# Three of eight input products on GpSimd, B in three bf16 parts, and dt spread through HBM in a fused Mamba-and-convolution kernel

## Chip, cores and metric

The kernel runs on the 8 cores of one Trainium2 chip, each with 4 of the 32 images (32 channels, 56 x 56). The cores do not talk to each other. The metric is the device time in microseconds of the slowest core.

## What is computed

Four blocks follow each other, each a residual on a normalised input. The change lies almost wholly in the second one.

```python
x = x + conv_rank4(_gn(x))          # L0: 3x3 convolutions, rank-4 mixing
x = x + mamba_block(_gn(x))         # L1
x = x + depthwise_5x5(_gn(x))       # L2
x = x + spatial_scans(_gn(x))       # L3: four passes of a line recurrence

# L1, for x1 and for a channel-shuffled x2 (two branches), L = 3136 steps:
u  = silu(causal_conv(W_in_x @ x)); z = W_in_z @ x
dt = softplus(W_dt @ (W_x_dt @ u) + b_dt)
B, C = W_x_B @ u, W_x_C @ u         # 16 states each
h[d,n] = exp(dt[d] * A[d,n]) * h[d,n] + (dt[d] * u[d]) * B[n]
y[d]   = sum_n h[d,n] * C[n]
out    = W_p @ ln(W_out @ (y + u*D) * silu(z) + skip)
```

## The kernel before

**Tiling.** The sequence of one image has 3136 steps, cut into 7 pieces of T = 448. A core has 4 images, so there are J = 28 chunks; chunk j is piece j // 4 of image j % 4. Both branches are held at once. The states are 64 channels x 16 states x 2 branches, and they are laid out as 8 units (`UNITS_M`) per chunk: a unit is [128 partitions, 2, 448]: 4 states x 32 channels on the partitions, two channel groups beside each other. A global unit number `gu` is 8 j + u.

**One unit** takes these steps. TensorE multiplies a selection matrix `sel` with the rows of B to spread four state rows over 128 partitions into the one PSUM bank `BK` (`spread_b`, L762, fp32). VectorE multiplies that by dt*u into an input slot `DB` (`times_b`, L996, 896 elements a partition). ScalarE puts the carried state in the slot's first column (`put_in`, L893) and makes exp(dt*A) in a PSUM pair (`decay`, L907, two instructions). VectorE runs the recurrence (`scan`, L1010). GpSimd multiplies the states by C (`times_c`, L656), and TensorE sums the states of two units (`add_states`, L776).

**Once in a chunk** there are: the two projections with x (`uz`, L721, L726), the SiLUs by exp, log and exp (L828 and L968, L835, L842, L961), the projection for dt (`dt_proj`, L733) and for B and C (`bc_proj`, L740), the softplus (L850, L852, L858; a rounding on GpSimd L1049 and its rest L1055; a log L864; L1062), the sum that gives dt (`dt_sum`, L977), dt*u on GpSimd (`dtu`, L1068), the copy of B and C out of PSUM (`bc_copy`, L873), `skip_d` (L767), `gate` (L985), `out_proj` (L751) and `out_copy` (L881). dt and dt*u (`DD`) are copied from SBUF to SBUF into `DDB` so that each quarter of the partitions has all channel groups (`spread`, 16 DMAs, L697), and C goes through HBM into `CS` (`spread_c`, L676 and L685).

**Order.** Every engine runs a list that is written out by hand: for j, for u. An engine waits at a semaphore in its place in the list, with all that stands behind it. TensorE's list for unit u begins with `spread_b(gu + 2)`; that of VectorE with `times_b(gu + 1)`, then `scan(gu)`; that of ScalarE has `put_in(gu + 1)` and `decay(gu + 1)`; that of GpSimd begins with `times_c(gu - 1)`. The spread of a unit waits until VectorE has read the unit before it out of `BK`. A class `Between` puts pieces of the input norm (j % 4 == 0), of the output projection (j % 4 == 1, L1199 to L1231) and of the depthwise convolution (j % 4 >= 2, L1295) at set units. SP issues all DMAs of the stage, in the order load_xs, spread_c, spread for each j.

Around this stage stand the rank-4 convolution with its norm ahead of it (0 to 124 us) and the depthwise rest and the spatial passes behind it.

Of the kernel before, what the change touches and what calls it, by code (L numbers as in the profile page):

```python
# [450 lines left out]


def scan_programs(nc, I, M, arena, early, bank, pairs, XH, XM, ksel, beta, s_xh, s_silu, s_om, s_ab, s_bc, between):
# [96 lines left out]
    def setup_vector(v):  # L550
# [12 lines left out]
        for br in range(BR):  # L563
# [4 lines left out]
            to = w_bc[cols, :].rearrange("p (k n r) -> p k n r", k=2, r=BR)  # L568
            other = w_bc[cols, :].rearrange("p (k n r) -> p k n r", k=2, r=BR)[:, :, :, 1 - br]
            done(nc.vector.tensor_copy(to[:, :, :, br], w_x[cols, 2:].rearrange("p (k n) -> p k n", k=2)))  # L570
            done(nc.vector.memset(other, 0.0))
# [1398 lines left out]
```

## Time and profile before

| | us |
|---|---|
| median of 3 runs | 1348.17 (1346.49 to 1349.32) |
| the profiled execution, its own time | 1349.89 |
| span of its slowest core, which the profile shows | 1348.1 |
| spans of all cores | 1337.8 to 1348.1 |

| engine | busy us | share |
|---|---|---|
| PE | 1110.9 | 82% |
| DVE (VectorE) | 915.6 | 68% |
| ACT (ScalarE) | 660.5 | 49% |
| POOL (GpSimd) | 619.3 | 46% |

The shares are means over stages that are bound by different things. The profiled execution is 1.7 us above the median.

### The profile page before, as it was taken

What the parts mean: (1) busy time and instruction counts of PE and PEld (TensorE: products, weight loads), DVE (VectorE), ACT (ScalarE), POOL (GpSimd) and SP (SyncE); (2) the same over time, 40 slices, a digit from 0 to 9 for tenths busy, and PEclk for the clock granted to TensorE, in tenths of its full rate; (3) what the DMA queues carried; (4) which work ended last, traced back from release to release, by engine and by line L of the source; (5) the groups of instructions that cost most, each with busy time, mean ns of one, the idle gap of its engine ahead of it and who ended that gap; (6) DMA issues with size and microseconds to landing.
All of it is one profiled execution on the core that took longest, in us unless ns stands there. A gap on an engine that the chain in (4) does not pass through costs nothing. (4 is left out here: it accounts for less than half of the span.)

```text
span 1348.1 us, 19552 instructions; the slowest of 8 cores (1337.8 to 1348.1 us)
## 1 busy us (share of the span) xinstructions
PE 1110.9 (82%) x6909; PEld 433.1 (32%) x6909; DVE 915.6 (68%) x1018; ACT 660.5 (49%) x1486; POOL 619.3 (46%) x410
## 2 busy tenths in 40 slices
PE   0998698878777978887888787888788879999996
PEld 0443222222222222222222222222222336666664
DVE  2242489798888988898889888988888772222222
ACT  1247455455454544454455445544553319646076
POOL 4000366576566666666666566656665420000001
PEclk9989556676677667766776677667767879999998
DMA  6600565455555555455546554655554000000001
GB/s 146 127 0 24 127 137 138 116 123 123 113 122 115 127 120 119 107 129 125 121 97 142 124 118 91 148 128 118 132 112 112 0 20 3 2 3 3 2 3 49
DMA packets 46580, 123.52 MB, mean 92 GB/s; under 512 B 17656, under 2 KB 23666, under 8 KB 46226
## 3 DMA queue, kind: packets, MB, share of 16 engines
q1 hardware_dynamic: 46482, 122.27, 39.9%
q8 instruction: 54, 0.88, 0.3%
q14 instruction: 44, 0.36, 0.1%
HBM read 56.16 MB, written 3.26 MB: 44 GB/s over the span
## 5 line engine op out<-in xcount | busy, mean ns | idle before, releaser
L656 POOL TENSOR_TENSOR a_arena<-a_arena 128x896 f32<-128x896 f32 x223 | 438.4, 1966 | 334.2 <-DVE a_arena L1010 237.0
L1010 DVE TENSOR_TENSOR_SCAN a_arena<-k_pair,a_arena 128x898 f32<-128x898 f32 x224 | 451.4, 2016 | 0.2
L762 PE MATMUL k_bank<-a_BC,a_sel 32*128 32x448 f32 x448 | 313.8, 790 | 166.6 <-DVE a_arena L996 165.0
L996 DVE TENSOR_TENSOR a_arena<-k_bank,a_arena 128x896 f32<-128x896 f32 x224 | 242.8, 1084 | 103.2 <-PE k_bank L762 100.1
L907 ACT ACTIVATE k_pair<-a_arena,a_a_neg 128x448 f32<-128x448 f32 x448 | 265.8, 627 | 81.3 <-DVE a_arena L1010 80.2
L762 PEld LDWEIGHTS k_bank<-a_BC,a_sel 32*128 32x128 f32 x448 | 86.7, 240 | 367.1 <-DVE a_arena L996 244.1
L776 PE MATMUL k_bank<-a_arena,k_ksel 128*32 128x448 f32 x896 | 139.4, 702 | 2.5 <-DVE a_arena L656 2.5
L1613 POOL TENSOR_TENSOR d_OUT<-d_OUT,d_X3BC 128x896 f32<-128x896 f32 x3 | 6.3, 2088 | 238.0 <-ACT d_OUT L1747 238.0
L1620 PE MATMUL k_bank<-d_warm 128*128 128x512 bf16 x484 | 110.0, 317 | 0.0
L850 ACT ACTIVATE a_TEMPS<-k_bank,a_b_dt 128x448 f32<-128x448 f32 x28 | 17.8, 634 | 173.5 <-PE k_bank L733 173.5
L245 PE MATMUL k_bank<-a_arena 96*128 96x448 f32 x168 | 70.9, 579 | 33.3 <-DMA a_arena<-a_arena 33.3
L1295 PE MATMUL k_bank<-k_X,k_w_d 64*64 64x208 f32 (+7 forms) x414 | 90.0, 405 | 0.1
L1821 DVE TENSOR_TENSOR d_ROWS_T<-k_pair,d_ROWS_T 128x56 f32<-128x56 f32 x109 | 23.6, 216 | 86.1 <-PE k_pair L1671 86.1
L1821 DVE TENSOR_TENSOR d_COLS_T<-k_pair,d_COLS_T 128x56 f32<-128x56 f32 x109 | 23.6, 216 | 85.6 <-PE k_pair L1671 85.6
L828 ACT ACTIVATE a_TEMPS<-k_bank,a_minus_bias 128x448 f32<-128x448 f32 x56 | 35.3, 634 | 89.0 <-PE k_bank L721 72.5
L304 ACT ACTIVATE k_X<-a_XH 32x112 f32<-32x112 f32 x112 | 45.2, 404 | 61.0 <-DVE a_XH L349 58.5
L1632 PE MATMUL k_pair<-d_BIASED,d_eye 128*64 128x56 f32 x872 | 63.4, 224 | 0.9 <-ACT d_BIASED L1720 0.9
L1671 PE MATMUL k_pair<-d_COLS_T,d_wr 128*64 128x52 f32 (+1 forms) x1308 | 60.9, 228 | 0.0
L1671 PE MATMUL k_pair<-d_ROWS_T,d_wr 128*64 128x52 f32 (+1 forms) x1308 | 60.9, 228 | 0.0
L344 DVE TENSOR_TENSOR a_arena<-k_bank,a_arena 128x448 f32<-128x448 f32 x28 | 17.5, 624 | 63.2 <-PE k_bank L245 63.2
L1295 PEld LDWEIGHTS k_bank<-k_X,k_w_d 64*64 64x64 f32 (+1 forms) x414 | 42.9, 167 | 53.1 <-issue 50.3
L1049 POOL TENSOR_SCALAR a_TEMPS<-a_TEMPS 128x448 f32<-128x448 f32 x28 | 47.8, 1708 | 20.7 <-ACT a_TEMPS L858 18.1
(176 smaller groups left out, 1314.8 us busy)
## 6 DMA issues: line engine op xcount, KB each, us to landing
a_arena<-a_arena SPq DMA_DIRECT2D x448, 112.0 KB, 2.3
a_arena<-c_scratch SPq DMA_DIRECT2D x224, 224.0 KB, 5.4
a_arena<-a_XH SPq DMA_DIRECT2D x112, 56.0 KB, 2.0
a_arena<-a_arena SPq DMA_DIRECT2D x12, 232.0 KB, 12.5
a_arena<-a_arena SPq DMA_DIRECT2D x12, 174.0 KB, 15.7
a_arena<-cw_scratch SPq DMA_DIRECT2D x4, 392.0 KB, 8.1
c_scratch<-a_BC SPq DMA_DIRECT2D x28, 56.0 KB, 1.8
out<-d_OUT SPq DMA_DIRECT2D x1, 1568.0 KB, 5.2
```

Source lines behind the costliest of these rows:

```text
L245: ins = nc.tensor.matmul(CV[u % 3][:, 0:CHW], wconv[:, kw, :], stv[:, i, c * ROWS:(c + 1) * ROWS, kw:kw + W], start=(kw == 0), stop=(kw == 2))
L656: eng.tensor_tensor(HC[:, gu % 4, :, :], HS[:, gu % UNITS_M, :, 1:], CS[:, g % C_SLOTS, gu % HALF_UNITS, :].unsqueeze(1).to_broadcast([P, ...
L762: nc.tensor.matmul(BK[:, 0:T], sel[:, u, :], BC[0:STATE_ROWS, k % 2, :], start=True, stop=True).then_inc(s_bsp, 1)
L776: ins = nc.tensor.matmul(Y[C * q:C * (q + 1), 0:T], ssum[:, :], HC[:, gu % 4, q % DG, :], start=False, stop=(pair % NG == NG - 1))
L907: ins = nc.scalar.activation(decays(gu, dg), DDB[:, k % 2, br * DG + dg, 0, :], ACT.Exp, scale=a_neg[:, a:a + 1])
L996: nc.vector.tensor_tensor(DB[:, gu % DB_SLOTS, :, 1:], BK[:, 0:T].unsqueeze(1).to_broadcast([P, DG, T]), DDB[:, k % 2, br * DG:(br + 1) * ...
L1010: nc.vector.tensor_tensor_scan(h, pairs[gu % 2][:, DA_AT:DA_AT + DG * T1], b, 0.0, ALU.mult, ALU.add).then_inc(s_scan, 1)
L1049: nc.gpsimd.tensor_scalar(VV, EE, 1.0, -1.0, ALU.add, ALU.add).then_inc(s_vv, 1)
L1295: ins = nc.tensor.matmul(to[:, :, w0 * B:w1 * B], w_d[src, t, dst], rhs[:, :, (w0 + band) * B:(w1 + band) * B], start=(n == 0), stop=(n == ...
L1620: nc.tensor.matmul(IDLE[:, 0:width], warm[:, 0:P], warm[:, 0:width], start=True, stop=True)
L1632: nc.tensor.matmul(CV[n % 2][m0:m0 + HALF_M, 0:STEP], eye[:, m0:m0 + HALF_M], BIASED[:, p % 2, at:at + STEP], start=True, stop=False)
L1671: ins = nc.tensor.matmul(CV[n % 2][m0:m0 + HALF_M, lo * B:hi * B], w, buf[:, at + (lo + band) * B:at + (hi + band) * B], start=False, stop ...
```

## The change

- **B in three bf16 parts.** `w_bc` gets four groups of 32 columns: B three times, and C. Four matmuls of 32 columns write them to four quarters of `BCP`. ScalarE rounds the upper one to bf16 (`b_upper`); TensorE subtracts it from the other two (`minus_upper`, with minus the identity in bf16); ScalarE rounds the middle one (`b_middle`), TensorE subtracts that (`minus_middle`), ScalarE rounds the lower one (`b_lower`). C is copied alone (`c_copy`). `sel` is stored three times over, in bf16, and one bf16 matmul of 96 rows spreads and adds the parts.
- **Units 1, 4 and 7** (`POOL_UNITS`): ScalarE copies the spread row from `BK` to SBUF (`copy_b` into `BS`), GpSimd multiplies (`times_b` in its list). The other five stay on VectorE. The input slots go from 3 to 5.
- **dt via HBM.** `DD` has one buffer; it is stored to HBM by one DMA (`store_dd`), and 4 DMAs read it back into `DDB` in place of 16 from SBUF.
- **Orders.** The spreads run in the order 0, 1, 4, 2, 3, 7, 5, 6, set by `SPREAD_AT`. The softplus rounding goes from GpSimd (one instruction) to ScalarE (two). `dt_sum` moves from u = 7 to u = 0 of the next chunk, `dtu` to u = 1; `silu_log`, `silu_sigmoid`, `sp_log` and others move. SP's list is load_xs, store_c, spread_c twice, store_dd, spread. The norm's and the projection's second matmul is made after the logarithm, in bank 0 alone. The depthwise products of a chunk are cut into 4 parts, not 3. `U` has 3 slots, not 4.

```diff
@@ constants @@
-DB_SLOTS = 3
+DB_SLOTS = 5
+POOL_FIRST, POOL_EVERY, POOL_N = 1, 3, 3
+POOL_UNITS = tuple(POOL_FIRST + POOL_EVERY * i for i in range(POOL_N))
+POOL_AT = {(0, 2): (0, POOL_UNITS[1]), (0, 4): (0, POOL_UNITS[2]), (0, 7): (1, POOL_UNITS[0])}
+SPREAD_AT = {0: ((0, 4), (0, 2)), 1: ((0, 3),), 2: ((0, 7),), 3: ((0, 5),), 4: ((0, 6),), 6: ((1, 0),), 7: ((1, 1),)}
+SPREAD_ORDER = (0, 1, 4, 2, 3, 7, 5, 6)
...
@@ sync @@
+        def store_dd(k):
+            sp.wait_ge(s_dtu, k + 1)
+            sp.dma_start(dd_dram[k % 2], DD[:, :, :]).then_inc(s_dst, 16)
         def spread(k):
-            sp.wait_ge(s_dtu, k + 1)
+            sp.wait_ge(s_dst, 16 * (k + 1))
...
-            for q in range(QUADS):
-                for n in range(NB):
-                    sp.dma_start(DDB[DB_ * n:DB_ * (n + 1), k % 2, q, :, :],
-                                 DD[DB_ * q:DB_ * (q + 1), k % 2, :, :]).then_inc(s_rep[k % 2], 16)
+            for n in range(NB):
+                sp.dma_start(DDB[DB_ * n:DB_ * (n + 1), k % 2, :, :, :].rearrange("p q a t -> p q (a t)"),
+                             dd_dram[k % 2].rearrange("(q p) a t -> p q (a t)", p=DB_)).then_inc(s_rep[k % 2], 16)
@@ tensor @@
-            nc.tensor.matmul(BCP[0:2 * STATE_ROWS, 0:T], w_bc[:, :], U[:, k % U_SLOTS, :],
-                             start=True, stop=True).then_inc(s_bcp, 1)
+            for rows in (UPPER, C_ROWS):
+                nc.tensor.matmul(BCP[rows, 0:T], w_bc[:, rows], rhs, start=True, stop=True).then_inc(s_bcp, 1)
+            for rows in (MIDDLE, LOWER):
+                nc.tensor.matmul(BCP[rows, 0:T], w_bc[:, rows], rhs, start=True, stop=False)
+        def minus_upper(k):
+            pe.wait_ge(s_hi, k + 1)
+            less, part = minus_eye[UPPER, :], B3[UPPER, k % 2, :]
+            nc.tensor.matmul(BCP[MIDDLE, 0:T], less, part, start=False, stop=True).then_inc(s_mh, 1)
+            nc.tensor.matmul(BCP[LOWER, 0:T], less, part, start=False, stop=False).then_inc(s_mh, 1)
...
-            nc.tensor.matmul(BK[:, 0:T], sel[:, u, :], BC[0:STATE_ROWS, k % 2, :], start=True, stop=True).then_inc(s_bsp, 1)
+            nc.tensor.matmul(BK[:, 0:T], sel[:, u, :], B3[:, k % 2, :], start=True, stop=True).then_inc(s_bsp, 1)
@@ scalar @@
+        def copy_b(gu):
+            act.wait_ge(s_bsp, UNITS_M * k + SPREAD_ORDER.index(u) + 1)
+            ge(act, s_dbp, POOL_N * (k - 1) + i + 1)
+            nc.scalar.activation(BS[:, i, :], BK[:, 0:T], ACT.Copy).then_inc(s_bs, 1)
...
+                if u == 0:
+                    copy_b(gu + 4)
+                    silu_log(j + 2)
+                    silu_sigmoid(j + 2)
+                put_in(gu + 1)
+                decay(gu + 1)
+                if u == 2:
+                    copy_b(gu + 5)
+                if u == 7:
+                    copy_b(gu + 2)
                 if u == 2:
                     dt_raw(j + 2)
+                    b_upper(j + 1)
+                    c_copy(j + 1)
...
@@ vector @@
-            if gu >= GU:
+            if gu >= GU or gu % UNITS_M in POOL_UNITS:
                 return
@@ gpsimd @@
+        def times_b(gu):
+            if u == POOL_FIRST:
+                rep_loaded(pool, k)
+            pool.wait_ge(s_bs, POOL_N * k + POOL_UNITS.index(u) + 1)
+            ge(pool, s_scan, gu - DB_SLOTS + 1)
+            row = BS[:, (u - POOL_FIRST) // POOL_EVERY, :]
+            nc.gpsimd.tensor_tensor(DB[:, gu % DB_SLOTS, :, 1:], row.unsqueeze(1).to_broadcast([P, DG, T]),
+                                    DDB[:, k % 2, br * DG:(br + 1) * DG, 1, :], ALU.mult).then_inc(s_dbp, 1)
...
                 if u == 0:
                     keep(j - 1, 1)
+                if u == 1:
                     if j > 0:
                         dtu(j + 1)
-                if u == 3:
-                    sp_rounded(j + 2)
+                if u == 5:
                     sp_rest(j + 2)
-                if u == 5:
+                if u == 7:
                     log_full(j + 2)
+                if (0, u) in POOL_AT:
+                    ahead, unit = POOL_AT[0, u]
+                    times_b((j + ahead) * UNITS_M + unit)
```

## Rows read from the trace of the kernel before

**Rows 1.** Busy time by stretch: us, each engine (instructions), granted clock, DMA share, GB/s.
```profile
161.41:1071.65 910.24, 746.36 (x2480) 225.05 (x2480) 786.41 (x620) 449.85 (x972) 575.35 (x375) 0.70 0.52 119
```

**Rows 2.** VectorE's timeline, first and last scans.
```profile
161.41 2.02 DVE L1010 TENSOR_TENSOR_SCAN a_arena<-k_pair,a_arena 128x898 f32<-128x898 f32 x1
...
1067.68 3.94 DVE L1010 TENSOR_TENSOR_SCAN a_arena<-k_pair,a_arena 128x898 f32<-128x898 f32 x2
```

**Rows 3.** VectorE's groups, 200 to 1000 us: busy, mean ns | idle before, releasers.
```profile
L1010 DVE TENSOR_TENSOR_SCAN a_arena<-k_pair,a_arena 128x898 f32<-128x898 f32 x195 | 393.0, 2016 | 0.2
L996 DVE TENSOR_TENSOR a_arena<-k_bank,a_arena 128x896 f32<-128x896 f32 x195 | 211.4, 1084 | 89.7 <-PE k_bank L762 87.9 <-issue 0.5
L977 DVE SCALAR_TENSOR_TENSOR a_arena<-a_TEMPS 128x448 f32<-128x448 f32 x24 | 34.7, 1447 | 0.0
L968 DVE TENSOR_SCALAR a_TEMPS<-a_TEMPS 128x896 f32<-128x896 f32 x24 | 19.0, 792 | 0.0
...
L985 DVE TENSOR_TENSOR a_TEMPS<-k_bank,a_arena 128x448 f32<-128x448 f32 x25 | 15.6, 625 | 14.8 <-PE k_bank L776 14.8
```

**Rows 4.** Timeline of PE and VectorE, 592 to 605 us.
```profile
593.97 1.86 PE L733 MATMUL k_bank<-a_arena,a_w_dtp 128*128 128x448 f32 x2
...
595.77 1.86 PE L762 MATMUL k_bank<-a_BC,a_sel 32*128 32x448 f32 x2
...
597.55 1.76 PE L740 MATMUL k_bank<-a_arena,a_w_bc 128*64 128x448 f32 x2
597.66 1.09 DVE L996 TENSOR_TENSOR a_arena<-k_bank,a_arena 128x896 f32<-128x896 f32 x1 [0.99 <-PE k_bank L762]
...
598.67 2.02 DVE L1010 TENSOR_TENSOR_SCAN a_arena<-k_pair,a_arena 128x898 f32<-128x898 f32 x1
...
603.57 1.01 PE L762 MATMUL k_bank<-a_BC,a_sel 32*128 32x448 f32 x2
...
604.52 0.96 PE L776 MATMUL k_bank<-a_arena,k_ksel 128*32 128x448 f32 x8
```

**Rows 5.** Short stretches, columns as in rows 1.
```profile
602.00:604.00 2.00, 2.00 (x6) 0.84 (x5) 2.00 (x2) 2.00 (x5) 1.74 (x2) 1.00 0.23 57
...
616.00:618.00 2.00, 0.00 (x0) 0.00 (x0) 2.00 (x6) 0.00 (x0) 1.85 (x1) 0.80 0.00 0
```

**Rows 6.** GpSimd's groups, 200 to 1000 us.
```profile
L656 POOL TENSOR_TENSOR a_arena<-a_arena 128x896 f32<-128x896 f32 x195 | 383.6, 1967 | 285.7 <-DVE a_arena L1010 211.3 <-PE k_bank L776 74.2
L1049 POOL TENSOR_SCALAR a_TEMPS<-a_TEMPS 128x448 f32<-128x448 f32 x25 | 42.7, 1708 | 2.5
```

**Rows 7.** ScalarE's groups, 200 to 1000 us.
```profile
L864 ACT ACTIVATE a_TEMPS<-a_TEMPS 128x448 f32<-128x448 f32 x24 | 13.5, 564 | 0.0
L873 ACT ACTIVATE a_BC<-k_bank 64x448 f32<-64x448 f32 x25 | 13.4, 537 | 14.8 <-PE k_bank L740 14.8
```

**Rows 8.** Timeline of PE, bf16 fillers at the end of the input norm.
```profile
120.02 1.49 PE L1110 MATMUL k_bank<-a_warm 128*128 128x512 bf16 x3
...
122.53 5.34 PE L1110 MATMUL k_bank<-a_warm 128*128 128x512 bf16 x24
```

**Rows 9.** Timeline of VectorE ahead of the scans, GpSimd idle beside it.
```profile
143.33 0.63 DVE L968 TENSOR_SCALAR a_TEMPS<-a_TEMPS 128x896 f32<-128x896 f32 x1 [7.55 <-ACT a_TEMPS L828]
143.87 0.62 DVE L977 SCALAR_TENSOR_TENSOR a_arena<-a_TEMPS 128x448 f32<-128x448 f32 x1
```

**Rows 10.** Timeline of SP's queue: DMA issues, first to last.
```profile
605.47 3.54 SPq L685 DMA_DIRECT2D a_arena<-c_scratch  x8
...
619.75 9.81 SPq L697 DMA_DIRECT2D a_arena<-a_arena  x16
```

**Rows 11.** DMA issues by tensor: KB each, median us to landing.
```profile
a_arena<-c_scratch SPq DMA_DIRECT2D x224, 224.0 KB, 5.4
...
c_scratch<-a_BC SPq DMA_DIRECT2D x28, 56.0 KB, 1.8
```

**Rows 12.** Timeline of VectorE in the last projection.
```profile
1080.41 0.62 DVE L1221 TENSOR_TENSOR k_norm_temps<-k_bank,k_norm_temps 128x448 f32<-128x448 f32 x1 [5.89 <-ACT k_norm_temps L1214]
```

More of the change, by code:

```diff
@@ L566, in setup_vector @@
             done(nc.vector.tensor_scalar(w_z[last, cols], w_z[last, cols], gam[last, br:br + 1], None, ALU.mult))
[L568 to L571, printed above, removed]
+            to = w_bc[cols, :].rearrange("p (k n r) -> p k n r", k=PARTS + 1, r=BR)
+            for part in range(PARTS - 1):
+                done(nc.vector.tensor_copy(to[:, part, :, br], w_x[cols, 2:2 + N]))
+            done(nc.vector.tensor_copy(to[:, PARTS - 1:, :, br], w_x[cols, 2:].rearrange("p (k n) -> p k n", k=2)))
+            done(nc.vector.memset(to[:, :, :, 1 - br], 0.0))
+        for rows in (MIDDLE, UPPER):
+            done(nc.vector.tensor_scalar(minus_eye[rows, :], eye[rows, rows], -1.0, None, ALU.mult))
+        done(nc.vector.tensor_copy(sel[:, :, :].rearrange("p n m -> p (n m)"), sel32))
         done(nc.vector.tensor_scalar(same[:, :], same[:, :], s12[:, 0:1], None, ALU.mult))
@@ L637, in ge, with on_vector, on_pool @@
             eng.wait_ge(sem, n)
+    def on_vector(gu):
+        return sum(u < gu % UNITS_M for u in VECTOR_UNITS) + gu // UNITS_M * N_VECTOR
+    def on_pool(gu):
+        return gu - on_vector(gu)
     def rep_loaded(eng, k):
@@ L790, in tensor @@
             for u in range(UNITS_M):
-                spread_b(j * UNITS_M + u + 2)
+                for n, unit in SPREAD_AT.get(u, ()):
+                    spread_b((j + n) * UNITS_M + unit)
                 if u == UZ_AT:
@@ L858, in sp_exp, with sp_rounded, sp_negated @@
             nc.scalar.activation(EE, EE, ACT.Exp, scale=-1.0).then_inc(s_ee, 1)
+        def sp_rounded(k):
+            if k >= J:
+                return
+            act.wait_ge(s_ee, k + 1)
+            nc.scalar.activation(VV, EE, ACT.Identity, bias=1.0).then_inc(s_vv, 1)
+        def sp_negated(k):
+            if k >= J:
+                return
+            act.wait_ge(s_vv, k + 1)
+            nc.scalar.activation(VV, VV, ACT.Identity, scale=-1.0, bias=1.0).then_inc(s_nv, 1)
         def sp_log(k):
@@ L922, in scalar @@
         sp_exp(1)
+        sp_rounded(1)
+        sp_negated(1)
         sp_log(1)
         silu_exp(2)
-        silu_log(2)
         put_in(0)
         decay(0)
+        copy_b(1)
         for j in range(J):
@@ L1034, in vector @@
                 if u == 0:
+                    if j > 0:
+                        dt_sum(j + 1)
                     silus(j + 2)
@@ L1090, in gpsimd @@
         dtu(1)
+        times_b(POOL_FIRST)
         for j in range(J):
@@ L1175, in __init__ @@
         onesb, center, ksel, eps = fixed
-        SQ, RS, T1 = (temps[:, i, :] for i in range(3))
-        LV = RS
-        CT, PR, VA = bank[0], bank[1], bank[0]
+        SQ, RS = (temps[:, i, :] for i in range(2))
+        LV, T1 = RS, SQ
+        CT, PR, VA = bank[0], bank[0], bank[0]
         self.w_c = w_c = M.sb("w_c", [P, P])
@@ L1327, with __init__ @@
 class Between:
-    def __init__(self, norm, s_xh, projection, depthwise, s_ab, s_bc):
-        n_center, n_variance, n_square, n_deviation, n_scale = norm
+    def __init__(self, norm, s_xh, projection, depthwise, s_ab):
+        n_center, n_variance, n_again, n_square, n_deviation, n_scale = norm
         def tensor(pe, j, u):
@@ L1389, in vector @@
             q, c = j % B, j // B
-            if q == 0 and c + 1 < NCH and u == 4:
+            if q == 0 and c + 1 < NCH and u == 5:
                 n_scale(v, c + 1)
@@ L1411, in part_scans @@
     s_bc = L.sem("bc_ready")
-    between = Between(input_norm, s_xh, projection, depthwise, s_ab, s_bc)
+    between = Between(input_norm, s_xh, projection, depthwise, s_ab)
     setup, scans = scan_programs(nc, I, L, Arena(arena), early, bank, pairs, XH, XM, ksel, beta, s_xh, s_silu, s_om,
```

228 lines of the change are left out of this document (153 added, 75 removed).

## The prediction

> **What bounds the kernel now.** I began with the busy time by stretch, as the change touches one stage. Its first scan starts at 161.41 us and its last ends at 1071.62 [rows 2], so 28 chunks take 910.2 us, 32.5 us each. In this stretch [rows 1], divided by 28, a chunk has 28.1 us of VectorE, 26.7 of PE at a mean clock of 0.70, 20.5 of GpSimd and 16.1 of ScalarE, and the DMA engines are busy for 0.52 of it. So VectorE sets the pace, and it still idles 4.4 us a chunk. The groups of VectorE say where: 89.7 us of its idle time, over 24.4 chunks (195 scans), stand ahead of `times_b` (L996), released by the spread matmul, 3.7 us a chunk; 14.8 us ahead of `gate`, 0.6 a chunk [rows 3]. The timeline says why. `spread_b` is an fp32 matmul of two records: 1.86 us where the array runs at 1.2 GHz and 1.01 us at 2.4 GHz, and early in a chunk it stands in PE's queue between `dt_proj` (1.86) and `bc_proj` (1.76), so `times_b` waits 0.99 [rows 4]. The granted clock is 1.00 (2.4 GHz) at 602 us, with PE at work without a gap before; it falls to 0.80 in the stretch from 616 us, in which PE does nothing [rows 5], and the next spreads take 1.85 us again.
>
> **Part by part, per chunk.**
>
> *Three products leave VectorE.* `times_b` is 1.084 us [rows 3], of which 0.08 lies under the next instruction (597.66 to the scan at 598.67 is 1.01 [rows 4]). VectorE keeps 28.1 - 3 x 1.0 = 25.1 us.
>
> *GpSimd gets them.* The nearest row is its product with C, of the same shape and also with a broadcast operand: 1.967 us [rows 6]. It adds 5.9 and loses the rounding, 1.708: 20.5 + 5.9 - 1.7 = 24.7 us. The timeline order leaves it in step: after scan 1 of a chunk it does C 1, B 4, C 2, C 3, B 7, C 4, rest, C 5, C 6, log, B 1', C 7, C 0', dtu. Laying these end to end, B 4 is ready 4.0 us after scan 1 ends and is wanted at 6.4 (one product of VectorE, gate, two scans, one product), B 7 at 10.2 and wanted near 14. It sits on the path only if GpSimd lags by over 2 us. What limits it is its wait for the sums of states, 74.2 us in the window or 3.0 a chunk [rows 6]: C 4 cannot overwrite a slot before TensorE has added the first pair, whose place is u = 4, behind the spread. Cheaper spreads bring that place forward.
>
> The Trainium skill (GPSIMD Engine Reference, 3.1 Elementwise) speaks against such a move: elementwise work stays on VectorE, which it has about twice as fast. The rows have 1967 to 1084 ns, 1.8 times. By that rule the change pays 5.9 us of one engine for 3.0 of another and is worth it only while GpSimd has room; the case where it has none is rival 1.
>
> *ScalarE* adds 3 copies of `BK`, 3 more copies of B, and 2 roundings for the one on GpSimd. A copy out of PSUM is 0.537 and an SBUF pass 0.564 [rows 7]: 16.1 + 6 x 0.54 + 2 x 0.56 = 20.4 us, still 5 below VectorE. It is not the bound, but `copy_b` of unit 4, `silu_log` and `silu_sigmoid` now stand ahead of `decay(1)`: 0.54 + 1.9 + 1.3 us after the denominators, against a scan, `dt_sum`, two SiLU products and a product (1.9 + 1.3 + 1.2 + 1.0 = 5.4) on VectorE. Cover is 1.6 us; without it each us late is a us of the chunk.
>
> *TensorE.* Eight spreads go from 1.01 or 1.86 us to one bf16 pass. The nearest rows are fillers of 512 columns: 0.22 us each at full clock and 0.50 at half [rows 8]; bounds 0.2 and 0.5. I take 0.25 and 0.45 and save 0.8 to 1.4 each, some 8 us of PE in all. The four 32-column matmuls of B and C should run side by side like those of `add_states`, whose 8 records take 0.96 us in all [rows 4], and the three small bf16 subtractions are under 0.5 each; both bounds (side by side, or 4 x 1.8 one after the other, +5.4) go into the range.
>
> *What of the 4.4 us of idle time stays.* At half clock, between the spread of unit 3 and that of unit 5, PE does `add_states`, `dt_proj`, the spread of 7, `bc_proj`, `out_proj` and in two chunks of four a part of the depthwise: 1.75 + 1.8 + 0.4 + 1.8 + 1.2 = 7.0, and 8.3 with the depthwise; with 0.5 for the spread of 3 ahead of it and 0.4 for that of 5, 7.9 to 9.2. VectorE has 7.3 us of other work there (product 3, gate, scans 1 to 3). It waits 0.6 to 1.9, mean 1.2. Behind that stretch the clock is up, as now at 602. With 0.6 for the gate and 0.4 for the SiLUs and small lags, 2.2 us stay.
>
> *Port contention.* `dt_sum` takes 0.62 us and the denominators 0.63 with GpSimd idle [rows 9]; in the stage they take 1.447 and 0.792 [rows 3]. With GpSimd busy for 24.7 of 27.8 us in place of 20.5 of 32.5 these 1.0 us of delay grow by 0.4 to 0.5. The Trainium skill (SBUF — State Buffer, Who interferes with whom) has such an instruction blocked for the whole of the GpSimd one; scan and `times_b`, with one operand in PSUM, are free of it. That trace agrees; the worst it would allow is rival 4.
>
> *dt via HBM.* `dtu` ends about 7.5 us after the chunk's first scan starts, and `DDB` is first wanted at about 22 (decay and product of the next unit 0): 14 us. Before, 16 issues took 9.81 us for 1.8 MB [rows 10]. Now a store of 0.45 MB and 4 loads of 0.45 MB: at the rate of those issues, 187 GB/s, 2.4 + 9.8, with 1.8 to land for the store [rows 11] and 0.6 to issue; at the rate of the C spread (8 x 224 KB, 3.54 us of issues and 5.4 to land the last, 205 GB/s [rows 10, 11]) about 13. So 13 to 14.6 us: just hidden, cost taken as 0. DMA load rises to 0.52 x 32.5 / 27.8 x 1.1 = 0.67.
>
> **Sum.** A chunk: 25.1 + 0.5 + 2.2 = 27.8 us; 28 of them 778.4, against 910.2: -131.8. Outside the loop: the second centring matmul stands after the logarithm, 1.0 to 1.9 us beside a ScalarE pass of 0.56, +1.2; B's chain of four more steps of about 0.5 for chunk 0, mostly beside dt, and the larger setup, +2; the same with the last projection, where VectorE now goes at 1080.41 [rows 12], +1. Together +4 (bounds -3 and +12). From the profiled execution's 1349.9: 1349.9 - 131.8 + 4 = 1222.1. It stands 1.7 above the median, so I predict 1220.
>
> **Rivals.**
>
> 1. *GpSimd binds, or only the moved work is gained.* GpSimd has 24.7 us plus its 3.0 of waiting for sums, 27.7, and if one product of B comes late by its own length in each chunk, 29.6. The same number comes when the waits stay as they are: 32.5 - 3.0 = 29.5. Then 28 x 3.0 = 84: 1349.9 - 84 + 4 = 1270, 1268 on the median's scale. For it: each engine is now nearly full and waits pass on. Against: the largest wait of now, for the spread, is what is made short.
>
> 2. *The array stays at half clock.* PE loses 8 us of work a chunk and has more gaps. At half clock throughout, `add_states`, `uz` and the exp behind `uz` come late as well: 1.9 at unit 5 plus 1.9 to 2 at the turn of the chunk, 30.5 us a chunk: 1349.9 - 56 + 4 = 1298, 1296. The Trainium skill (TensorE: Matmul & The Clock Gate, HAM oscillation) has short bursts of matmuls with gaps fall back to the lower clock; rows 5 show such a fall. Against: the stretch from `dt_proj` to `out_proj` stays dense, and it is behind that stretch that the clock is up now.
>
> 3. *Floor.* All waits go but the gate's: 25.1 + 0.5 + 0.6 = 26.2: 1349.9 - 176.4 + 4 = 1177.5, 1176. Against: the half-clock stretch above.
>
> 4. *Port.* `dt_sum`, the denominators and a quarter of the projection's add each wait out a whole GpSimd instruction: 2.25 x 1.97 less the 1.0 of now, +3.4 in place of 0.5: 30.7 a chunk, 1302.
>
> 5. *Slower: the loop through HBM closes.* `dtu`, store, load, first product, scan 7, scan 0, `dt_sum`, `dtu` is a ring: 8.6 us on the engines and the DMA chain. It decides when the chain passes 24 us, for 8.6 + 24 = 32.6. At 26 us, which is half the rate of the issues above for 2.25 MB, a chunk takes 34.6: 1349.9 + 59 + 4 = 1413. For it: stored and loaded bytes share the queue with the C spread. Against: 187 to 205 GB/s now.
>
> **Numbers.** Forecast (1195 to 1245) 0.50; rival 1 (to 1285) 0.22; rival 2 0.10; floor 0.08; rival 4 0.04; slower 0.05; no change, 0.01. A difference under 0.2% is what a measurement of this kernel does not tell from none. The range goes from near the floor, 1180, to near rival 2, 1292, and leaves out some 0.1 above and 0.06 below. Faster 0.94, same 0.01, slower 0.05; for steps that I have not seen I give 0.90, 0.02 and 0.08.
>
> **What would show it.** Right: 28 chunks in about 780 us; VectorE busy near 25.5 us a chunk with L996 x140; its idle time in front of products falling from 3.7 to about 1.2; GpSimd near 24.7, with its B products at about 1.97; granted clock still near 0.7. Wrong: VectorE waiting for GpSimd ahead of scans 1, 4 or 7 (rival 1); clock near 0.5 and waits for `uz` (rival 2); `dt_sum` at 2 us or more (rival 4); decay or the first product of a chunk waiting for a DMA (rival 5). What would upset it most is a ring that I did not follow, such as a copy by ScalarE late behind a decay, with the next spread, and so the next product, waiting for the one bank `BK`.

## The result, and the profile after

| | before | after |
|---|---|---|
| median, us | 1347.33 (1345.36 to 1349.32, 4 runs) | 1208.24 (1207.18 to 1219.86, 4 runs) |
| profiled execution, its own time | 1349.89 | 1207.18 |
| span of its slowest core | 1348.1 | 1205.3 |
| 28 chunks, first scan to last | 910.2 | 766.1 |
| span outside them | 437.9 | 439.2 |

The ratio is 0.8965 (0.8946 to 0.8984). The forecast was 1220 (1180 to 1292). The highest run, 1219.86, is one in which the cores of one die stood at a lower granted clock than the others; the ratio is of the runs without that.

The stage as one stretch, which answers [rows 1]; columns are us, busy time of PE, PEld, VectorE, ScalarE and GpSimd, then granted clock, DMA share, GB/s:
```profile
162.81:928.93 766.12, 500.80 (x2514) 152.78 (x2514) 714.27 (x535) 563.78 (x1195) 677.70 (x433) 0.81 0.71 157
```
Divided by 28, a chunk is 27.36 us, with 25.5 of VectorE, 24.2 of GpSimd, 20.1 of ScalarE and 17.9 of PE. VectorE idles 1.85 us (4.4 before). VectorE has 2.6 us less work, yet the chunk is 5.15 us shorter: half of the gain is waits that are gone. Whether the other half is the moved work, this profile alone can't say.

The first product, the first scan, and the last scan (VectorE's timeline), for [rows 2]:
```profile
161.58 1.09 DVE L1143 TENSOR_TENSOR a_arena<-k_bank,a_arena 128x896 f32<-128x896 f32 x1 [4.97 <-DMA a_arena<-dd_scratch]
162.81 2.03 DVE L1157 TENSOR_TENSOR_SCAN a_arena<-k_pair,a_arena 128x898 f32<-128x898 f32 x1
...
926.90 2.03 DVE L1157 TENSOR_TENSOR_SCAN a_arena<-k_pair,a_arena 128x898 f32<-128x898 f32 x1 [1.53 <-ACT k_pair L1038]
```

VectorE's groups from 200 to 900 us, for [rows 3]: busy, mean ns | idle before, releasers:
```profile
L1157 DVE TENSOR_TENSOR_SCAN a_arena<-k_pair,a_arena 128x898 f32<-128x898 f32 x204 | 407.4, 2012 | 6.2 <-ACT k_pair L1038 5.9
L1143 DVE TENSOR_TENSOR a_arena<-k_bank,a_arena 128x896 f32<-128x896 f32 x127 | 136.9, 1078 | 40.2 <-PE k_bank L847 25.8 <-issue 7.0 <-DMA a_arena<-dd_scratch 6.5
L1124 DVE SCALAR_TENSOR_TENSOR a_arena<-a_TEMPS 128x448 f32<-128x448 f32 x25 | 42.1, 1683 | 0.0
L1116 DVE TENSOR_SCALAR a_TEMPS<-a_TEMPS 128x896 f32<-128x896 f32 x24 | 30.8, 1282 | 0.0
...
L1132 DVE TENSOR_TENSOR a_TEMPS<-k_bank,a_arena 128x448 f32<-128x448 f32 x25 | 15.2, 607 | 0.0
```
Read against the rows of before: the wait ahead of the products fell from 3.7 us a chunk to 1.6 (40.2 us over 25.5 chunks), of which 1.0 is for the spread; the gate waits for nothing; no scan waits for GpSimd. But `dt_sum` (L1124) and the denominators (L1116), both with all operands in SBUF, grew from 1447 and 792 ns to 1683 and 1282.

GpSimd's groups, 200 to 900 us, for [rows 6]. The second is its product with B:
```profile
L703 POOL TENSOR_TENSOR a_arena<-a_arena 128x896 f32<-128x896 f32 x203 | 397.1, 1968 | 64.2 <-PE k_bank L861 33.0 <-DVE a_arena L1157 18.0 <-issue 12.6
L1220 POOL TENSOR_TENSOR a_arena<-a_BS,a_arena 128x896 f32<-128x896 f32 x77 | 138.0, 1792 | 6.7 <-issue 6.6 <-PE k_bank L861 0.2
```

PE's timeline in the chunk whose first scan starts at 603.86, for [rows 4], with VectorE's product 5 at the end. L847 is the spread, L797 `dt_proj`, L806 and L808 `bc_proj`, L861 `add_states`:
```profile
604.94 0.36 PE L847 MATMUL k_bank<-a_B,a_sel 96*128 96x448 bf16 x1 [0.64 <-ACT a_BS L1012]
610.40 0.55 PE L847 MATMUL k_bank<-a_B,a_sel 96*128 96x448 bf16 x1 [5.09 <-DVE a_arena L1143]
610.88 1.72 PE L861 MATMUL k_bank<-a_arena,k_ksel 128*32 128x448 f32 x8
612.53 1.86 PE L797 MATMUL k_bank<-a_arena,a_w_dtp 128*128 128x448 f32 x2
614.19 0.58 PE L847 MATMUL k_bank<-a_B,a_sel 96*128 96x448 bf16 x1
614.70 0.96 PE L806 MATMUL k_bank<-a_arena,a_w_bc 128*32 128x448 f32 x2
614.71 0.96 PE L808 MATMUL k_bank<-a_arena,a_w_bc 128*32 128x448 f32 x2
...
617.99 0.35 PE L847 MATMUL k_bank<-a_B,a_sel 96*128 96x448 bf16 x1
618.38 1.09 DVE L1143 TENSOR_TENSOR a_arena<-k_bank,a_arena 128x896 f32<-128x896 f32 x1 [0.74 <-PE k_bank L847]
```
A spread now takes 0.35 us at full clock and 0.55 to 0.58 at half (1.01 and 1.86 before). The array did nothing from 605.3 to 610.4, and what follows runs at half clock (`dt_proj` 1.86) until it is back up at 614.7. From the spread of unit 3 (610.40) to that of unit 5 (617.99) it has no gap: 7.6 us, and VectorE's product 5, which waits for the latter, stands idle for 0.74.

Four successive chunks, each from first scan to first scan, columns as in the first fence:
```profile
491.35:518.69 27.34, 17.77 (x82) 4.95 (x82) 26.20 (x20) 21.52 (x46) 24.65 (x17) 0.81 0.53 119
518.69:547.86 29.17, 17.77 (x83) 5.03 (x82) 28.02 (x26) 21.94 (x46) 26.85 (x18) 0.82 0.83 185
547.86:575.03 27.17, 19.58 (x103) 6.41 (x103) 24.43 (x19) 19.70 (x42) 22.57 (x15) 0.81 0.75 168
575.03:603.86 28.83, 19.80 (x105) 6.53 (x105) 26.20 (x19) 20.14 (x44) 24.45 (x16) 0.82 0.69 152
```
Where the block's other work (norm, residual) comes to VectorE the chunk is nearly VectorE's alone (28.02 of 29.17); where the depthwise comes to PE (x103, x105) VectorE idles 2.7 us.

DMA issues: KB each, median us to landing, for [rows 11]:
```profile
a_arena<-dd_scratch SPq DMA_DIRECT2D x112, 448.0 KB, 7.9
a_arena<-c_scratch SPq DMA_DIRECT2D x224, 224.0 KB, 5.7
dd_scratch<-a_arena SPq DMA_DIRECT2D x28, 448.0 KB, 2.6
...
c_scratch<-a_CR SPq DMA_DIRECT2D x28, 56.0 KB, 7.4
```
The small store of C lands after 7.4 us where it took 1.8: it now stands in one queue with the large loads of dt. In the kernel `dt_sbuf` below, with the same order of issues and dt kept in SBUF, it takes 1.8 again.

### The profile page after: what moved, and what is told of

Its sections match the earlier page's. It is cut to its first block and busy times, and to the rows that moved or that the text cites. A ratio compares the mean times of both kernels' runs of the same rounds, so it can differ in the third digit from the quotient of the medians.

```text
span 1205.3 us, 19677 instructions; the slowest of 8 cores (1195.0 to 1205.3 us)
## 1 busy us (share of the span) xinstructions
PE 859.6 (71%) x6951; PEld 358.9 (30%) x6951; DVE 849.2 (70%) x941; ACT 775.5 (64%) x1710; POOL 718.3 (60%) x466
## 5 line engine op out<-in xcount | busy, mean ns | idle before, releaser
L847 PE MATMUL k_bank<-a_B,a_sel 96*128 96x448 bf16 x224 | 94.6, 422 | 227.4 <-DVE a_arena L1143 170.4
L1143 DVE TENSOR_TENSOR a_arena<-k_bank,a_arena 128x896 f32<-128x896 f32 x140 | 150.8, 1077 | 46.5 <-PE k_bank L847 26.3
L1220 POOL TENSOR_TENSOR a_arena<-a_BS,a_arena 128x896 f32<-128x896 f32 x84 | 150.4, 1791 | 15.2 <-issue 7.0
L861 PE MATMUL k_bank<-a_arena,k_ksel 128*32 128x448 f32 x896 | 130.4, 663 | 2.4 <-DVE a_arena L703 1.6
L847 PEld LDWEIGHTS k_bank<-a_B,a_sel 96*128 96x128 bf16 x224 | 23.5, 105 | 316.6 <-DVE a_arena L1143 203.3
L1455 PE MATMUL k_bank<-k_X,k_w_d 64*64 64x208 f32 (+7 forms) x414 | 84.4, 380 | 0.0
L1983 DVE TENSOR_TENSOR d_ROWS_T<-k_pair,d_ROWS_T 128x56 f32<-128x56 f32 x109 | 23.6, 216 | 86.2 <-PE k_pair L1833 86.2
L1983 DVE TENSOR_TENSOR d_COLS_T<-k_pair,d_COLS_T 128x56 f32<-128x56 f32 x109 | 23.6, 216 | 85.6 <-PE k_pair L1833 85.6
L1012 ACT ACTIVATE a_BS<-k_bank 128x448 f32<-128x448 f32 x84 | 45.3, 539 | 48.7 <-PE k_bank L847 48.7
L797 PE MATMUL k_bank<-a_arena,a_w_dtp 128*128 128x448 f32 x56 | 51.8, 1028 | 6.4 <-DVE a_arena L1109 6.4
L1833 PEld LDWEIGHTS k_pair<-d_COLS_T,d_wr 128*64 128x64 f32 x1308 | 46.9, 137 | 28.8 <-DVE d_COLS_T L1983 28.5
```

Source lines behind the costliest of these rows:

```text
L847: nc.tensor.matmul(BK[:, 0:T], sel[:, u, :], B3[:, k % 2, :], start=True, stop=True).then_inc(s_bsp, 1)
L861: ins = nc.tensor.matmul(Y[C * q:C * (q + 1), 0:T], ssum[:, :], HC[:, gu % 4, q % DG, :], start=False, stop=(pair % NG == NG - 1))
L1143: nc.vector.tensor_tensor(DB[:, gu % DB_SLOTS, :, 1:], BK[:, 0:T].unsqueeze(1).to_broadcast([P, DG, T]), DDB[:, k % 2, br * DG:(br + 1) * ...
L1220: nc.gpsimd.tensor_tensor(DB[:, gu % DB_SLOTS, :, 1:], row.unsqueeze(1).to_broadcast([P, DG, T]), DDB[:, k % 2, br * DG:(br + 1) * DG, 1, ...
L1455: ins = nc.tensor.matmul(to[:, :, w0 * B:w1 * B], w_d[src, t, dst], rhs[:, :, (w0 + band) * B:(w1 + band) * B], start=(n == 0), stop=(n == ...
L1833: ins = nc.tensor.matmul(CV[n % 2][m0:m0 + HALF_M, lo * B:hi * B], w, buf[:, at + (lo + band) * B:at + (hi + band) * B], start=False, stop ...
```

## The experiments

Each chunk time is the stage of that kernel's profile divided by 28, as above. The chunk of before is 32.51, that of after 27.36. Ratios are to the kernel before, run on the same chip.

**One part alone: the spread in one bf16 pass, put into the kernel before.** It leaves out the lower bits of B, and with them the two extra roundings and the three subtractions that the change needs.
```diff
+B1 = M.sb("B1", [STATE_ROWS, 2, T], BF16)
...
-nc.tensor.matmul(BK[:, 0:T], sel[:, u, :], BC[0:STATE_ROWS, k % 2, :]
+nc.tensor.matmul(BK[:, 0:T], sel[:, u, :], B1[:, k % 2, :]
...
```


> The kernel before with one part alone: the spread of B is one bf16 pass over 32 rows; ScalarE copies B as bf16 and C as fp32 in two instructions. It leaves out the lower bits of B. Account of the prediction (3.7 us a chunk of waiting for the spread come from its length at half clock in PE's queue): 1.5 to 2.5 us a chunk go, 1280 to 1307 us. Rival (VectorE waits in fact for what stands ahead of the spread in PE's queue, the length of the spread itself matters little): over 1325 us.

Measured: 1243.31 us, 0.9229 (0.9203 to 0.9256). Its stage:
```profile
156.58:962.30 805.72, 521.39 (x2258) 153.25 (x2258) 779.66 (x620) 461.87 (x1001) 575.01 (x375) 0.74 0.59 134
```
and its group of products:
```profile
L1000 DVE TENSOR_TENSOR a_arena<-k_bank,a_arena 128x896 f32<-128x896 f32 x192 | 206.0, 1073 | 11.7 <-PE k_bank L765 11.7
```
A chunk is 28.78 us, with 27.8 of VectorE and 0.93 of idle time. This part takes 104 of the 139 us, by taking away 3.5 of the 4.4 us of idle time. I had expected 41 to 68, and the rival under 23: more was gained than either allowed.

**The same part undone in the kernel after.**
```diff
-sel = M.sb("sel", [PARTS_P, UNITS_M, P], BF16)
-minus_eye = M.sb("minus_eye", [PARTS_P, STATE_ROWS], BF16)
+sel = M.sb("sel", [PARTS_P, UNITS_M, P])
+minus_eye = M.sb("minus_eye", [PARTS_P, STATE_ROWS])
...
-B3 = M.sb("B3", [PARTS_P, 2, T], BF16)
+B3 = M.sb("B3", [PARTS_P, 2, T])
```


> The changed kernel with B's parts, the selection matrix and minus the identity in fp32: the same instructions, but each spread takes two fp32 records (1.0 us at full clock, 1.86 at half) for one bf16 pass (0.36 or 0.55). Account of the prediction (slow spreads ahead of the products are what VectorE waited for): waits for the spread come back, 1.5 to 2.5 us a chunk, 1250 to 1277 us. Rival (the new order alone hides the spreads, their length does not matter): under 1220 us.

Measured: 1307.96, 0.9706 (0.9682 to 0.973); 99.7 us above the kernel after, more than the 43 to 70 expected. The three subtractions become fp32 as well. The stage:
```profile
162.47:1028.90 866.43, 671.53 (x2818) 214.08 (x2818) 731.90 (x535) 563.60 (x1195) 679.13 (x433) 0.86 0.62 139
```
and the groups of VectorE's products and of the spread, 200 to 900 us:
```profile
L1143 DVE TENSOR_TENSOR a_arena<-k_bank,a_arena 128x896 f32<-128x896 f32 x113 | 122.8, 1087 | 79.0 <-PE k_bank L847 78.5
...
L847 PE MATMUL k_bank<-a_B,a_sel 96*128 96x448 f32 x358 | 201.3, 648 | 133.5 <-DVE a_arena L1143 89.7 <-ACT a_BS L1012 35.7 <-ACT a_B L994 8.1
```
A chunk takes 30.95 us; VectorE idles 4.8 of it, 3.5 ahead of products (79.0 us over 22.6 chunks). That is about as much as before the change, at a granted clock of 0.86 where before had 0.70. So two passes bring the waits back although the mean clock is higher. A spread still takes 1.86 us where the clock is down, so this run does not say what the clock alone is worth.

**The moved products back on VectorE** (parts of B, HBM route and the work moved to ScalarE kept).
```diff
-POOL_FIRST, POOL_EVERY, POOL_N = 1, 3, 3
+POOL_FIRST, POOL_EVERY, POOL_N = 1, 3, 0
...
-SPREAD_ORDER = (0, 1, 4, 2, 3, 7, 5, 6)
+SPREAD_ORDER = (0, 1, 2, 3, 4, 5, 6, 7)
...
```


> The changed kernel with all eight products of B on VectorE again (no copies of B rows for GpSimd, spreads in the order 0 to 7, two units ahead); bf16 parts, dt via HBM and the other orders stay. Account of the prediction (VectorE's work sets the pace): VectorE gets 3 x 1.0 us a chunk back and loses some 0.3 of port delay, so about 2.7 us x 28 = 76 us more than the changed kernel's 1207: 1283 us, between 1265 and 1295. Rival (GpSimd with its 24 us a chunk, or a ring through it, sets the pace of the changed kernel): with GpSimd relieved of 5.4 us VectorE's return costs less than its own size, under 1250.

Measured: 1217.82, 0.9037 (0.9015 to 0.9059): the move of three products, the largest single item of the prediction's sum, is worth 9.6 us. The prediction's account had 1265 to 1295. The rival's time (under 1250) came; its cause, GpSimd, is tested below. The stage:
```profile
164.38:939.50 775.12, 508.47 (x2513) 155.08 (x2513) 759.89 (x619) 523.82 (x1110) 537.68 (x349) 0.79 0.69 155
```
and VectorE's groups, 200 to 900 us:
```profile
L1137 DVE TENSOR_TENSOR a_arena<-k_bank,a_arena 128x896 f32<-128x896 f32 x202 | 216.1, 1070 | 7.5 <-PE k_bank L847 5.5 <-DMA a_arena<-dd_scratch 1.3
L1110 DVE TENSOR_SCALAR a_TEMPS<-a_TEMPS 128x896 f32<-128x896 f32 x24 | 28.6, 1190 | 0.0
...
L1118 DVE SCALAR_TENSOR_TENSOR a_arena<-a_TEMPS 128x448 f32<-128x448 f32 x25 | 14.9, 596 | 0.0
```
`dt_sum` (L1118) takes 596 ns here and 1683 in the kernel after. The timelines show why: first one chunk of the kernel after, then one of this kernel, GpSimd and VectorE.
```profile
605.75 1.92 POOL L703 TENSOR_TENSOR a_arena<-a_arena 128x896 f32<-128x896 f32 x1
605.80 2.35 DVE L1124 SCALAR_TENSOR_TENSOR a_arena<-a_TEMPS 128x448 f32<-128x448 f32 x1
...
609.58 0.59 DVE L1118 SCALAR_TENSOR_TENSOR a_arena<-a_TEMPS 128x448 f32<-128x448 f32 x1
609.73 2.23 POOL L703 TENSOR_TENSOR a_arena<-a_arena 128x896 f32<-128x896 f32 x1 [1.09 <-DVE a_arena L1151]
```
In the kernel after, `dt_sum` starts 0.05 us behind a product of GpSimd and ends 0.48 us behind that product's end, 2.35 us in place of some 0.6. Here GpSimd has nothing to do for 1.09 us, `dt_sum` starts first, and it is GpSimd's product that takes longer (2.23 us in place of 1.92).

So the three products, 3.0 us, leave VectorE only 1.6 us lighter (27.14 to 25.51): 1.1 us comes back in `dt_sum`, 0.1 in the denominators and 0.2 elsewhere. Of the 1.6, another 1.3 comes back as idle time (0.5 to 1.85), and 0.3 us a chunk is left.

**Two units on GpSimd in place of three.**
```diff
-POOL_FIRST, POOL_EVERY, POOL_N = 1, 3, 3
+POOL_FIRST, POOL_EVERY, POOL_N = 1, 3, 2
...
```


> The changed kernel with two products on GpSimd (units 1 and 4) and six on VectorE. Where VectorE has eight the time is 1217.8, where it has five 1208.2. Theory C (each binds the other): GpSimd has 22.4 us, VectorE 26.5, so 26.9 to 27.2 us a chunk and 1196 to 1206 us, less than either. Theory D: as with three, 1205 to 1212 us.

Measured: 1208.53, 0.8974 (0.8951 to 0.8998). A chunk is 27.36 us with 26.3 of VectorE and 1.0 idle: the work of VectorE and its waits trade one for one between two and three units. That is theory D's range; theory C, by which two units would beat three, missed.

**dt by 16 transfers within SBUF, as before.**
```diff
-sp.dma_start(dd_dram[k % 2], DD[:, :, :]).then_inc(s_dst, 16)
...
+for q in range(QUADS):
+    for n in range(NB):
+        sp.dma_start(DDB[DB_ * n:DB_ * (n + 1), k % 2, q, :, :],
+                     DD[DB_ * q:DB_ * (q + 1), :, :]).then_inc(s_rep[k % 2], 16)
...
```


> The changed kernel with dt and dt*u copied from SBUF to SBUF by 16 DMAs, as before, in place of the store to HBM and 4 loads. Account of the prediction (this path is just hidden, cost 0): 1200 to 1215 us. Rival (16 issues of 0.6 us in SP's one queue push the loads of x and C behind them, now that a chunk is 27 us): 1220 us or more, with waits for DMAs on PE or GpSimd.

Measured: 1203.67, 0.894 (0.8917 to 0.8962), within the 1200 to 1215 expected and the lowest time of a kernel that leaves nothing out. VectorE at the start of its stage:
```profile
158.51 1.08 DVE L1144 TENSOR_TENSOR a_arena<-k_bank,a_arena 128x896 f32<-128x896 f32 x1
159.68 2.03 DVE L1158 TENSOR_TENSOR_SCAN a_arena<-k_pair,a_arena 128x898 f32<-128x898 f32 x1
```
and its DMA issues of dt:
```profile
a_arena<-a_arena SPq DMA_DIRECT2D x448, 112.0 KB, 2.3
```
The first product stands 3.1 us earlier, without the 4.97 us that it waited for `dd_scratch`. In the chunks the HBM route costs the idle time that the groups of after showed, 6.5 us in five chunks from 200 us on; here it is nil, though other waits take half of it back (27.26 us a chunk). The intervals of the two ratios overlap, so that 4.6 us is likely and not certain.

**Half of the work of one engine's B products.** Each leaves out one channel group of a product with B: GpSimd's, VectorE's, both.
```diff
-nc.gpsimd.tensor_tensor(DB[:, gu % DB_SLOTS, :, 1:], row.unsqueeze(1).to_broadcast([P, DG, T]),
+nc.gpsimd.tensor_tensor(DB[:, gu % DB_SLOTS, 0:1, 1:], row.unsqueeze(1).to_broadcast([P, 1, T]),
...
-nc.vector.tensor_tensor(DB[:, gu % DB_SLOTS, :, 1:], BK[:, 0:T].unsqueeze(1).to_broadcast([P, DG, T]),
+nc.vector.tensor_tensor(DB[:, gu % DB_SLOTS, 0:1, 1:], BK[:, 0:T].unsqueeze(1).to_broadcast([P, 1, T]),
```


> The changed kernel where GpSimd's product of B covers only the first of the two channel groups of units 1, 4 and 7 (the other keeps what the slot held), so GpSimd loses some 3 x 0.85 = 2.5 us a chunk and nothing else changes. Theory A, formed after the run with all products on VectorE cost only 10 us (GpSimd's list, or the ring through it, sets the pace of the changed kernel): the pace falls by 1 to 1.5 us until VectorE's own 25.5 us bind, 1165 to 1182 us. Theory B (VectorE sets the pace, the 1.9 us of its idle time are waits for TensorE): unchanged, 1200 us or more.

> The changed kernel where VectorE's five products of B cover only the first of the two channel groups: VectorE loses some 5 x 0.47 = 2.3 us a chunk. Theory A (GpSimd sets the pace): almost nothing, 1195 to 1208 us. Theory B (VectorE sets it): most of 2.3 x 28 = 65 us, under 1165 us.

> The changed kernel with the products of B on one channel group only, on VectorE and on GpSimd at once (the other group keeps what the slot held): 2.3 us a chunk less on the one and 2.5 on the other. Either alone took 5 us or nothing off the time. Theory C (VectorE and GpSimd bind each other: each alone is caught by the other): together they give 1.0 to 1.5 us a chunk, 1165 to 1182 us. Theory D (a ring through TensorE and its list, the one bank for spreads and the parts of B, sets the pace by itself): 1190 us or more.

Measured, with what VectorE and GpSimd have in a chunk:

| | median | ratio | chunk | VectorE | GpSimd |
|---|---|---|---|---|---|
| after | 1208.24 | 0.8965 (0.8946 to 0.8984) | 27.36 | 25.5 | 24.2 |
| GpSimd's half | 1217.13 | 0.9029 (0.9001 to 0.9057) | 27.71 | 25.1 | 21.9 |
| VectorE's half | 1201.76 | 0.8908 (0.8867 to 0.8949) | 26.85 | 23.6 | 24.2 |
| both | 1188.26 | 0.8816 (0.8783 to 0.8849) | 26.75 | 22.8 | 21.8 |

2.3 us off GpSimd gain nothing, so its work is not the bound. 1.9 us off VectorE gain 0.5 in this profile but 0.2 by the medians (in the profiled execution the first scan of the slowest core starts at 176.03, 13 us later than in the kernel after, and that lies outside the chunks). 2.7 and 2.4 off the two gain 0.6 in this profile, 0.7 by the medians. So neither theory A nor theory B holds: VectorE's work is not the bound by itself either. With both halved, 1188.26 lies between the ranges of C (to 1182) and D (from 1190), nearer to D. What is left is mostly waits for spreads. In the kernel with both halved:
```profile
L1143 DVE TENSOR_TENSOR a_arena<-k_bank,a_arena 128x448 f32<-128x448 f32 x130 | 79.9, 614 | 75.8 <-PE k_bank L847 66.5 <-DMA a_arena<-dd_scratch 9.2
```
75.8 us over 26 chunks is 2.9 us each. The table has the slowest core of each kernel. In the same execution of the kernel with both halved, the stage of core 4 and that of core 7, the slowest, differ, columns as in the first fence:
```profile
158.48:889.80 731.32, 494.58 (x2513) 152.39 (x2513) 642.18 (x535) 563.27 (x1195) 612.39 (x433) 0.83 0.73 165
...
161.33:910.30 748.97, 520.40 (x2514) 157.72 (x2513) 639.39 (x535) 563.75 (x1195) 611.37 (x433) 0.79 0.71 161
```
They run the same program. Core 4 has a granted clock of 0.83 and a chunk of 26.1 us, core 7 0.79 and 26.7 us, and PE's busy time differs by 0.9 us a chunk. So a lower clock goes with a longer chunk here; which of the two brings the other no run separates. That GpSimd's half made it slower was unexpected. Its cores range from 26.9 us a chunk at a clock of 0.81 to 27.8 at 0.79. The timeline of core 7 (PE, ScalarE, VectorE) has a stall in a chunk with depthwise:
```profile
454.43 0.55 PE L822 MATMUL k_bank<-a_B,a_minus_eye 32*32 32x448 bf16 x1
...
454.91 3.05 PE L1455 MATMUL k_bank<-k_X,k_w_d 128*128 128x224 f32 x8
455.02 0.53 ACT L994 ACTIVATE a_B<-k_bank 32x448 bf16<-32x448 f32 x1 [4.25 <-PE k_bank L822]
...
457.75 0.58 PE L847 MATMUL k_bank<-a_B,a_sel 96*128 96x448 bf16 x1
...
458.43 1.09 DVE L1143 TENSOR_TENSOR a_arena<-k_bank,a_arena 128x896 f32<-128x896 f32 x1 [5.54 <-issue]
```
B's last part is copied at 455.02, but the first spread of the next chunk stands in PE's queue behind eight depthwise matmuls at half clock (3.05 us; 1.72 at full), and VectorE idles 5.5 us. The profile's "issue" names no releaser; that it is the spread which ends at 458.33 is read from the order of the lines.

**B's parts one unit earlier.**
```diff
 if u == 3:
+    minus_upper(j + 1)
     skip_d(j)
 if u == 4:
-    minus_upper(j + 1)
     add_states(j * NG)
+    minus_middle(j + 1)
...
-if u == 5:
-    minus_middle(j + 1)
...
+    b_middle(j + 1)
 if u == 4:
     sp_rounded(j + 2)
-    b_middle(j + 1)
-if u == 5:
     b_lower(j + 1)
```


> The changed kernel with B's parts one unit earlier: minus_upper at u = 3 ahead of skip_d, minus_middle at u = 4 on TensorE, b_middle at u = 3 and b_lower at u = 4 on ScalarE. The changed kernel has 0.5 us a chunk of waiting ahead of the first product of the next chunk (0.9 in chunks with depthwise products). Theory D (the chain of B's parts, behind slow depthwise matmuls, is on the ring): that waiting goes and 0.4 to 0.6 us a chunk with it, 1190 to 1198 us. Theory C: the waiting only moves, 1202 to 1210 us.

Measured: 1230.31, 0.9138 (0.9113 to 0.9163), slower than the kernel after by 22 us; both expectations missed. ScalarE's copy of the last part, 300 to 900 us:
```profile
L993 ACT ACTIVATE a_B<-k_bank 32x448 bf16<-32x448 f32 x21 | 11.2, 533 | 29.2 <-PE k_bank L822 29.2
```
The wait ahead of the next chunk's first product is gone, but the copy now holds ScalarE's list for 1.4 us a chunk (0.7 in the kernel after) ahead of decays. Summed over the stage, scans now wait 0.7 us a chunk for decays (0.3 in the kernel after) and the product of unit 6 waits 0.95 us (0.5), so the waiting only moved and grew: the chunk takes 28.17 us.

**Fillers to hold the clock up**: 24 of 64 columns behind each of two spreads in the kernel before, 32 behind one in the kernel after.
```diff
+if u in (0, 1) and j > 0:
+    for _ in range(24):
+        nc.tensor.matmul(Y[:, T:T + 64], warm[:, 0:P], warm[:, 0:64], start=False, stop=False)
```


> The kernel before with 24 short bf16 fillers (64 columns of zeros, added to columns of the Y bank that nobody reads) behind the spread of units 0 and 1 of each chunk, where PE waits anyway. The prediction's account (the wait for the spread comes from the half clock early in a chunk): clock in the stage well above 0.70, and a third to a half of the 3.7 us of waiting goes, 1290 to 1325 us. Rival (it comes from fp32 spreads and their places in PE's queue at any clock): within 1% of 1347.

> The changed kernel with 32 such fillers behind the spreads of u = 0. Theory A (GpSimd's list sets the pace): the clock rises above 0.81 in the stage and the time stays within 8 us of 1207. The prediction's account (the 2 us of waits left are waits for PE at half clock): 1.2 us a chunk, 1165 to 1185 us.

Measured: 1334.85, 0.9905 (0.9879 to 0.9931), and 1208.07, 0.8965 (0.8941 to 0.899). In before the mean clock rose from 0.70 to 0.75 and 12.5 us went, 0.4 us a chunk; the prediction's account had 1290 to 1325, so the rival's range (within 1%) is the one that held. In after it did not rise (0.80), so that run says nothing of the clock, only that the fillers cost nothing.

## Why the prediction was right, and where its working was not

The time was off by 12 us, 1%, and most terms of the sum came near. What brings them was read wrong: a sum over the engine's work and its waits can be right and still credit the wrong edit.

| step, us a chunk | forecast | measured |
|---|---|---|
| three products off VectorE | -3.0 | -3.0 |
| port delay, against before | +0.5 | +0.73 |
| VectorE's work | 25.6 | 25.5 |
| idle time of VectorE before, after | 4.4, 2.2 | 4.4, 1.85 |
| chunk | 27.8 | 27.36 |
| outside the chunks, in all | +4 | +1.3 |

- **Which part brings the gain: wrong.** In the sum, -3.0 stood for the products and -2.2 for the waits. The ladder of runs, each against the one before it, gives 32.51 to 28.78 for the one-pass spread; 28.78 to 27.68 for all the rest but the products; and 27.68 to 27.36 for the products. The step that failed is "what of the 4.4 us of idle time stays". I counted 2.2 us with the products gone and added the -3.0 as if the two terms were independent. With all eight products on VectorE only 0.5 us of idle time stays, and taking three away brings 1.3 us of it back: most of the work saved turns into waits and port delay. That VectorE then has less to do while PE works through its queue between two spreads is my reading of why. The one-pass spread, in contrast, is worth nearly the same in either order: 3.7 us a chunk put in first, 3.6 taken out last (27.36 to 30.95). All the other parts together bring 1.6 us without it (32.51 to 30.95) and 1.4 with it. What the three products alone would bring beside two-pass spreads was not run.
- **VectorE's work: right in sum, with a term missing.** 28.1 less 3.0 plus the measured 0.73 makes 25.8, not 25.5. The kernel with the one-pass spread alone has 27.8 in place of 28.1 with no product moved, so the rest came with the spread; the forecast had port delay lower by about as much, and the two misses cancel. That is luck.
- **The cause of the waits: half right.** The stretch of PE from the spread of unit 3 to that of unit 5 was put at 7.9 to 9.2 us against 7.3 of VectorE, with 1.2 of waiting; the timeline has 7.6, and products wait 1.0 for spreads. That 7.6 lies so near is in part luck: the spreads at half clock were longer than forecast, and the clock was back up in the middle of the stretch, at 614.7. What part the clock has was not forecast well either: with two passes and a mean clock of 0.86 all the waits are back, while in the kernel before 0.05 more clock took 12.5 us.
- **Port contention: mechanism right, size low.** I scaled the 1.0 us of before by GpSimd's share. It grew by 0.73 (0.24 in `dt_sum`, 0.49 in the denominators), as the place of an instruction beside GpSimd's matters and not its share: in the kernel without moved products `dt_sum` is free of it (596 ns) and the denominators are not (1190). The Trainium skill (SBUF — State Buffer, Who interferes with whom) says that a VectorE instruction with at most one input in SBUF, outside the 2-port modes, does not contend with GpSimd. The trace agrees: scan and product, with one operand in PSUM, kept their 2.01 and 1.08 us beside a busier GpSimd.
- **GpSimd 24.7: right** at 24.2; its product was put at 1.967 and takes 1.79. The order keeps it in step as worked out: unit 4 ready 3.8 us after scan 1 (4.0 forecast). Its wait for sums fell from 3.0 to 1.3 a chunk.
- **ScalarE 20.4: right** (20.1). Its cover of 1.6 us ahead of the decays mostly held: scans wait 0.24 a chunk for them.
- **PE: 8 us less forecast, 8.8 measured.** The spread is 0.35 and 0.55 to 0.58, above the 0.25 and 0.45 taken and, at half clock, above its upper bound. The matmuls of B and C do run side by side (L806 and L808 start 10 ns apart).
- **dt via HBM at nothing: nearly.** The loads land after 7.9 us, and late in five of the chunks from 200 us on; without the route the kernel takes 4.6 us less. The first chunk, where nothing covers it, was missed: 4.97 us of wait.
- **Granted clock near 0.7: wrong**, 0.81 with less work on the array.
- **Rivals.** GpSimd as the bound (1) fell: no scan waits for it, and 2.3 us off it gained nothing. Its other half, that only the moved work is gained, did not come either: the one-pass spread brought 104 us with no work moved. Half clock (2), port at 2 us (4) and the loop through HBM (5) did not come. The floor (3) was 26.2; the nearest to it is 26.75, with both products halved, and 26.1 on another core of that execution.

What stays open: why a chunk still takes 26.1 to 26.7 us with 22.8 to 22.9 us of VectorE, and so what sets the pace of the kernel after. The waits name the spread, and each spread waits for the one bank `BK` that the last product reads. A second bank would test that; it was not tried. The clock is a rival, since chunk and clock differ together between cores. Nor was it settled why the mean clock rose.

## What to carry to other kernels

Where the bounding engine waits for a short step of another at each turn, shorten that step first: one matmul pass in place of two gave three quarters of this gain without moving any work (in the kernel that leaves out the lower bits of B; with all three parts, undoing it cost 99.7 of the 139 us). Work moved off an engine is worth what its timeline then lets go of, so cost the idle time once with the work moved and once without: here three products, 3.0 us, ended as 0.3 us of time, while the shorter step was worth about the same with or without the other parts. Before work goes to GpSimd, list VectorE's instructions with both operands in SBUF that will then stand beside it, and charge them for it: here 1.1 us on `dt_sum` alone, a third of what was moved.
